# A state-space block with a routed feed-forward on one core: ScalarE's readings of the small products four units later, their banks in two chains, the skip term by transposes, and the cleared image first

## The edit

The unit numbers of nearly all small products move. ScalarE now reads each of them about four units after TensorE's program makes it, where it was one to two units. The convolution of the batch after next goes to the middle of the batch and its two halves to the two banks, `CB` and `PJ`; its SiLU and that of z go from unit 1 of the next batch to unit 14, the copies of the turned u from units 14 and 15 to units 0 and 1 of the next, the norm from unit 2 to 10. The skip term is made by ScalarE, which scales x_conv by D into `cx` (two activations of 128 by 512 per batch), and TensorE adds it by transposes in place of the diagonal product. At the start the image of B is cleared first; the load of `xT` is split in three, with the third part behind that clearing, and `sorted_tokens` is cleared at unit pair 7 of the first batch.

```diff
 
 
-PE_DT = 1
-PE_BC = 2
-PE_Z0 = 4
-PE_BTOK = 5
-PE_Z1 = 6
-PE_OUT = 10
-PE_CONV0 = 9
+PE_DT = 0
+PE_BC = 1
+PE_Z0 = 3
+PE_BTOK = 4
+PE_Z1 = 5
+PE_CONV0 = 6
+PE_CONV1 = 9
+PE_OUT = 11
 PE_UT0 = 12
 PE_UT1 = 13
-PE_CONV1 = 14
-ACT_SILU = 1
-ACT_NORM = 2
-ACT_DT = 3
-ACT_Y = 4
-ACT_EXP = 4
+ACT_UT = 0
+ACT_SKIP = 2
+ACT_DT = 4
+ACT_EXP = 5
 ACT_BC = 5
 ACT_SQ = 6
-ACT_BTOK = 7
+ACT_Y = 6
 ACT_Z0 = 7
-ACT_SQ3 = 7
+ACT_BTOK = 8
+ACT_SQ3 = 8
 ACT_Z1 = 9
+ACT_NORM = 10
 ACT_CONV0 = 11
-ACT_UT = 14
+ACT_SILU = 14
 GATE_AT = 8
-DVE_LOG = 5
-DVE_DELTA = 9
+DVE_LOG = 4
+DVE_DELTA = 8
 DVE_RES = 12
-DVE_STAT = 12
-POOL_U = 9
+DVE_STAT = 13
+POOL_U = 8
 POOL_NORM = 14
 SP_B_OUT = 4
...
         ones = sb("ones", [P, P], BF16)
         x1T = cx
+        skip_of = lambda b: sq[:, 1, :, :] if b.last else cx[:, :, :]
         key8 = sb("key8", [P, NT, NE])
         lgt = sb("lgt", [P, NT, NE])
...
                 sp.dma_start(dst, src).then_inc(s_w, 16)
 
-            sp.dma_start(xTs[:, 1:, KC - 1:KC - 1 + L], xT[:, 1:, :]).then_inc(s_xT[1], 16)
-            sp.wait_ge(s_zs, 1)
-            sp.dma_start(xs_d.rearrange("(j p) c -> p j c", p=P),
-                         zero[:, :].unsqueeze(1).to_broadcast([P, RINGS * RING, XW])).then_inc(s_zf, 16)
+            sp.dma_start(xTs[:, 1, KC - 1:KC - 1 + L], xT[:, 1, :]).then_inc(s_xT[1], 16)
+
+            def clear_sorted():
+
+                sp.wait_ge(s_zs, 1)
+                sp.dma_start(xs_d.rearrange("(j p) c -> p j c", p=P),
+                             zero[:, :].unsqueeze(1).to_broadcast([P, RINGS * RING, XW])).then_inc(s_zf, 16)
 
             def clear_diagonals():
...
 
             clear_diagonals()
+            sp.dma_start(xTs[:, 2:, KC - 1:KC - 1 + L], xT[:, 2:, :]).then_inc(s_xT[2], 16)
             load_tokens(Batch(0, 0))
             first = Batch(0, 0)
...
                     if p == SP_XTOK:
                         load_tokens(nb)
+                        if b.first:
+                            clear_sorted()
 
             def last_body(b):
...
                 if i < NH:
                     wait(pe, s_yc, NH * (b.n - 1) + h + 1)
+                    pe.wait_ge(s_xd, NH * b.n + h + 1)
                     for j in range(TT):
-                        nc.tensor.matmul(Y[:, h, j * P:(j + 1) * P], xc[:, b.par, h, j * P:(j + 1) * P],
-                                         diagd[:, h, :], start=(j == 0), stop=False)
+                        nc.tensor.matmul(Y[:, h, j * P:(j + 1) * P], skip_of(b)[:, h, j * P:(j + 1) * P],
+                                         ident[:, :], is_transpose=True, start=(j == 0), stop=False)
                 pe.wait_ge(s_hc, b.unit(i) + 1)
                 for a in range(2):
...
                         pe.wait_ge(s_zr, 2 * nb.n + 1)
                         z(nb, 1, PJ[:, :])
+                    if i in (PE_CONV0, PE_CONV0 + 1) and b.has_two_more:
+                        if i == PE_CONV0:
+                            if b.first:
+                                pe.wait_ge(s_xT[2], 16)
+                            pe.wait_ge(s_btc, nb.n + 1)
+                        conv(n2, 0, [2 * (i - PE_CONV0), 2 * (i - PE_CONV0) + 1], CB[:, :])
+                    if i in (PE_CONV1, PE_CONV1 + 1) and b.has_two_more:
+                        if i == PE_CONV1:
+                            pe.wait_ge(s_zr, 2 * nb.n + 2)
+                        conv(n2, 1, [2 * (i - PE_CONV1), 2 * (i - PE_CONV1) + 1], PJ[:, :])
                     if i in (PE_OUT, PE_OUT + 1) and not b.first:
                         if i == PE_OUT:
-                            pe.wait_ge(s_btc, nb.n + 1)
+                            if b.has_two_more:
+                                pe.wait_ge(s_cx, 2 * n2.n + 1)
+                            else:
+                                pe.wait_ge(s_btc, nb.n + 1)
                         out_proj(b.step(-1), CB, [2 * (i - PE_OUT), 2 * (i - PE_OUT) + 1])
-                    if i in (PE_CONV0, PE_CONV0 + 1) and b.has_two_more:
-                        if i == PE_CONV0:
-                            pe.wait_ge(s_zr, 2 * nb.n + 2)
-                        conv(n2, 0, [2 * (i - PE_CONV0), 2 * (i - PE_CONV0) + 1], PJ[:, :])
                     if i == PE_UT0:
                         if b.has_two_more:
-                            pe.wait_ge(s_cx, 2 * n2.n + 1)
+                            pe.wait_ge(s_cx, 2 * n2.n + 2)
                         else:
                             pe.wait_ge(s_zr, 2 * nb.n + 2)
                         turn_u(nb, 0, PJ)
                     if i == PE_UT1:
-                        pe.wait_ge(s_btc, nb.n + 1)
+                        if b.first:
+                            pe.wait_ge(s_cx, 2 * n2.n + 1)
                         wait(pe, s_oa, b.n)
                         turn_u(nb, 1, CB)
-                    if i in (PE_CONV1, PE_CONV1 + 1) and b.has_two_more:
-                        if i == PE_CONV1:
-                            pe.wait_ge(s_utc, NH * nb.n + 1)
-                        conv(n2, 1, [2 * (i - PE_CONV1), 2 * (i - PE_CONV1) + 1], PJ[:, :])
                     if b.before_last:
                         for h in range(2):
...
             nc.scalar.activation(one_silu[:, :], ident[:, 0:1], ACT.Silu)
             act.wait_ge(s_w, 144)
-            act.wait_ge(s_prep, 5)
+            act.wait_ge(s_prep, 3)
 
             def copy_conv(b, h, bank=PJ[:, :]):
                 act.wait_ge(s_conv, 2 * b.n + h + 1)
                 nc.scalar.activation(cx[:, h, :], bank, ACT.Identity, bias=cb[:, h:h + 1]).then_inc(s_cx, 1)
+
+            def skip(b):
+
+                act.wait_ge(s_xc, B if b.last else b.n + 2)
+                for h in range(NH):
+                    nc.scalar.activation(skip_of(b)[:, h, :], xc[:, b.par, h, :], ACT.Identity,
+                                         scale=dsk[:, h:h + 1]).then_inc(s_xd, 1)
 
             def silu_x(b):
...
             copy_conv(first.step(1), 0, ub_bank(1, 1))
 
+            def u_in(b, h):
+                copy_u(b, h, (PJ, CB)[h][:, :])
+
             def body(b):
                 nb, n2 = b.step(1), b.step(2)
                 for i in range(NU):
                     decay(b, i)
-                    if b.first and i == 0:
+                    if b.first and i == ACT_UT:
                         copy_u(b, 0, CB[:, :])
                         copy_u(b, 1, ub_bank(1, 0))
-                    if i == ACT_SILU:
+                    if not b.first and i in (ACT_UT, ACT_UT + 1):
+                        u_in(b, i - ACT_UT)
+                    if b.first and i == ACT_UT + 1:
                         copy_conv(nb, 1)
                         silu_x(nb)
                         silu_z(b)
-                    if i == ACT_NORM and b.has_two_before:
-                        normalize(b.step(-2))
+                    if i == ACT_SKIP:
+                        skip(b)
                     if i == ACT_DT:
                         softplus_in(nb)
-                    if i in (ACT_Y, ACT_Y + 1) and not b.first:
-                        copy_y(b.step(-1), i - ACT_Y)
                     if i == ACT_EXP:
                         softplus_exp(nb)
...
                     if i == ACT_SQ:
                         square(nb, 1)
+                    if i in (ACT_Y, ACT_Y + 1) and not b.first:
+                        copy_y(b.step(-1), i - ACT_Y)
+                    if i == ACT_SQ + 1:
                         square(nb, 2)
                     if i == ACT_Z0:
...
                     if i == ACT_Z1:
                         copy_z(nb, 1)
+                    if i == ACT_NORM and b.has_two_before:
+                        normalize(b.step(-2))
                     if i == ACT_CONV0 and b.has_two_more:
-                        copy_conv(n2, 0)
-                    if i == ACT_UT:
-                        copy_u(nb, 0, PJ[:, :])
-                    if i == ACT_UT + 1:
-                        copy_u(nb, 1, CB[:, :])
+                        act.wait_ge(s_y, b.unit(NH))
+                        copy_conv(n2, 0, CB[:, :])
+                    if i == ACT_SILU:
+                        if b.has_two_more:
+                            copy_conv(n2, 1)
+                            silu_x(n2)
+                        silu_z(nb)
                     if b.before_last:
                         early_copies(i)
...
                 for s in range(NS):
                     decay(b, s)
-                    if s == ACT_SILU:
-                        silu_z(b)
-                    if s == ACT_NORM:
+                    if s in (ACT_UT, ACT_UT + 1):
+                        u_in(b, s - ACT_UT)
+                    if s == ACT_SKIP:
+                        skip(b)
+                    if s == LAST_NORM_IN:
                         normalize(b.step(-2))
                     if s in (ACT_Y, ACT_Y + 1):
...
             last.then_inc(s_prep, 1)
             nc.vector.tensor_copy(wdtb[:, :, :], wx[:, :, 0:1].to_broadcast([P, NH, P])).then_inc(s_prep, 1)
-            for h in range(NH):
```

(11 more changed lines are left out.)

## The program it belongs to

```python
xz = x @ W_in.T;  x_in, z = split(xz)
x_conv = silu(causal_conv(x_in, conv_w) + conv_b)
ssm_in = x_conv @ W_xproj.T            # 1 column dt, 16 of B, 16 of C
delta = softplus(dt_raw @ W_dt.T + b_dt);  A = -exp(A_log)
h = exp(delta * A) * h + delta * B * x_conv      # 256 channels x 16 states, over 512 tokens
y = (sum over the states of h * C  +  x_conv * D) * silu(z)
x = layernorm(x + y @ W_out.T)
x = layernorm(x + w_top1 * gelu(x @ W1[top1]) @ W2[top1])
```

## Baseline

| what | us |
| --- | --- |
| median of 3 runs (lowest, highest) | 636.3 (634.96, 636.48) |
| the profiled execution: its own time, its span | 635.04, 633.3 |
| busy TensorE, VectorE, GpSimd, ScalarE | 531.3, 450.0, 441.6, 378.7 |
| first input product of a scan begins | 42.16 |
| from one gating (L1095) to the next, in the middle batches (237.85 to 294.06) | 56.2 |
| issue of the clearing of `sorted_tokens` (2600 KB) to its landing | 21.5 |
| granted TensorE clock, mean of the span | 0.929 |

### One profiled run, no edit

The page is one execution under the profiler, slowest core; times in us unless marked ns, Lnnn a source line. Parts: engine busy times, 40 slices in busy tenths (PEclk is TensorE's granted clock), DMA queues, the critical chain, the costliest instruction groups (busy, mean ns, idle before and its releaser), DMA issues.

```text
span 633.3 us, 13210 instructions
## 1 busy us (share of the span) xinstructions
PE 531.3 (84%) x4587; PEld 425.9 (67%) x4588; DVE 450.0 (71%) x711; ACT 378.7 (60%) x609; POOL 441.6 (70%) x299
## 2 busy tenths in 40 slices
PE   7769899899989988998999899797978620899990
PEld 4246676777767676776767676686967510799990
DVE  2337976997799599869968986999788450266662
ACT  2877558936955893596579359847440111677750
POOL 1006896878669777866976786697658677188884
PEclk9978899999999999999999999989979655799996
DMA  7964433234243323334242334325114111222210
GB/s 201 264 232 186 138 116 134 72 134 150 102 138 114 138 72 134 118 134 138 92 159 72 134 100 150 132 91 167 67 67 167 34 46 50 48 73 72 66 47 6
DMA packets 38326, 72.11 MB, mean 114 GB/s; under 512 B 13422, under 2 KB 24050, under 8 KB 35968
## 3 DMA queue, kind: packets, MB, share of 16 engines
q1 hardware_dynamic: 36000, 67.13, 32.6%
q0 software_dynamic: 2272, 4.24, 2.1%
HBM read 61.84 MB, written 9.97 MB: 113 GB/s over the span
## 4 chain that ended last, share of the span: by engine, by line
PE 32%; issue 19%; ACT 15%; DVE 14%; POOL 10%; SPq 4%; DMA 3%; DVEq 1%; ACTq 1%; POOLq 0%
PE UB L578 10%; PE Y L592 8%; DVE hs L1088 8%; POOL out_dram L1445 6%; PE PJ L513 5%; ACT da L880 5%; DVE sq L1071 4%; POOL sorted_tokens L1434 3%; SPq L402 2%; PE CB L558 2%; DMA B_diagonals<-sz 2%; ACT x L892 2%; ACT ex L834 1%; ACT relu L836 1%; ACT L880 1%
## 5 line engine op out<-in xcount | busy, mean ns | idle before, releaser
L1373 POOL TENSOR_TENSOR hc<-hs,csb 128x1024 f32<-128x1024 f32 x128 | 314.8, 2467 | 142.9 <-DVE hs L1088 84.2
L1088 DVE TENSOR_TENSOR_SCAN hs<-da,UB 128x512 f32<-128x512 f32 x256 | 294.7, 1202 | 78.5 <-ACT da L880 39.9
L578 PEld LDWEIGHTS UB<-diagb,uT 64*128 64x128 f32 x2048 | 132.0, 192 | 81.8 <-DVE hs L1088 45.1
L578 PE MATMUL UB<-diagb,uT 64*128 64x128 f32 x2048 | 156.7, 293 | 30.2 <-DVE hs L1088 24.4
L880 ACT ACTIVATE da<-delta,A 128x512 f32<-128x512 f32 x256 | 166.5, 713 | 13.8 <-DVE hs L1088 12.5
L592 PE MATMUL Y<-ident,hc 128*128 128x128 f32 x1024 | 139.7, 281 | 3.4 <-POOL hc L1373 3.4
L592 PEld LDWEIGHTS Y<-ident,hc 128*128 128x128 f32 x1024 | 112.4, 142 | 17.0 <-POOL hc L1373 3.9
L815 ACT ACTIVATE cx<-PJ,cb 128x512 f32<-128x512 f32 x14 | 9.6, 687 | 89.5 <-PE PJ L513 89.5
L513 PE MATMUL PJ<-x,wconv 128*128 (+1 forms) x112 | 55.5, 622 | 2.7 <-ACT zraw L915 2.7
L1445 POOL DMA_INDIRECT out_dram<-hs,num x39 | 40.3, 1033 | 10.9 <-issue 9.0
L1310 DVE SCALAR_TENSOR_TENSOR hs<-Y,hs 128x128 f32<-128x128 f32 x39 | 13.7, 351 | 47.5 <-PE Y L778 39.9
(11 more groups left out here) (177 smaller groups left out, 543.3 us busy)
## 6 DMA issues: line engine op xcount, KB each, us to landing
csb<-C_rows SPq DMA_DIRECT2D x64, 512.0 KB, 3.7
diagb<-B_diagonals SPq DMA_DIRECT2D x16, 1024.0 KB, 6.5
sorted_tokens<-zero SPq DMA_DIRECT2D x1, 2600.0 KB, 21.5
hs<-sorted_tokens SPq DMA_DIRECT2D x40, 65.0 KB, 1.8
B_diagonals<-sz SPq DMA_DIRECT2D x2, 1024.0 KB, 17.1
xtok<-in_x SPq DMA_DIRECT2D x8, 256.0 KB, 4.1
w_sb<-in_w SPq DMA_DIRECT2D x1, 2048.0 KB, 14.3
diagb<-in_w SPq DMA_DIRECT2D x1, 2048.0 KB, 7.8
```

Of the source, the lines that this page charges most:

```text
L578: last = nc.tensor.matmul(token_rows(b.buffer(i), r, j), uT[rows, b.par, j, h, :], diagb[rows, g, j, :, at:at + 2], start=True, stop=True)
L1088: nc.vector.tensor_tensor_scan(hs[:, i % NB4, a, :], da[:, i % NB4, a, :], UB[b.buffer(i)][:, :, :, a].rearrange("p j t -> p (j t)"), 0.0, ...
L1373: nc.gpsimd.tensor_tensor(hc[:, i % NB4, :, :], hs[:, i % NB4, :, :], csb[:, p % NCB, :, :], ALU.mult).then_inc(s_hc, 1)
```

## Forecast, written ahead of the run

TensorE was taken to set the pace in the middle batches, VectorE close behind. From 636.3 us, 9 off for the pipeline, 4.7 off for the start and 1 added were written as 621.6, said as 622 us, range 609 to 632.

## Measured

Change in run time: -0.29%.

The changed kernel took 633.96 us (median of 20 runs, 632.76 to 639.35) against 636.52 us for the kernel before on the same chips: a ratio of 0.9971, interval 0.9959 to 0.9984. That is 0.3% faster where 2.2% was forecast.

What follows compares the result with a forecast made beforehand.

Steps and rivals of the forecast that it cites:

- 636.3 - 9 - 4.7 + 1: Whole kernel: 636.3 us, less 9 for the pipeline, less 4.7 for the start, plus 1 for clearing the sorted tokens.
- About three units of slack, some 10 us, cover most of the clearing; I charge 1 us: Second batch: clearing the sorted tokens, 21.5 us to landing, stands before the C rows; slack hides all but 1 us.
- With the image cleared first, 4.7 us won: Start: the first input product, at 42.16 us before, is then bound by the turned u, copied by 37.4 us.
- the second bound of the first product: Start: once the image is cleared first, the turned u, copied by 37.4 us, bounds the first input product.
- TensorE sets the pace, 9 us won over the whole pipeline: Middle batches: TensorE's waits for input and skip products total 27.4 us; 15 stay, 9 of the other 12 are won.
- The skip by transposes: Each batch: making the skip term by transposes saves TensorE under 0.2 us; ScalarE's two added scalings fall into slack.
- Two waits of TensorE around each gating, 2.1 us, stay: Each gating: waits of 0.92 and 1.16 us come from the buffer order and remain, 15 us in 7.3 periods.
- the 15 us that the forecast set aside for these waits: Around the gatings: 2.1 us in each of 7.3 periods, 15 of 27.4 us of TensorE's waits, not won.
- the later readings leave TensorE waiting for a bank: Rival: three or four slots a batch, 0.5 us more each, some 3 us in eight batches: 640 us; slower, chance 0.08.

## Looking back

### Why the prediction was wrong

The main cause of the measured outcome: the new order won more than was hoped for, and two things that it came with gave nearly all of it back. With the clearing of the sorted tokens cut into pieces and TensorE's loop written out, the same order took 621.4 us, 15.7 us less than the kernel before beside it (637.1 us); as made, it took 634.0 us. The 12.6 us between the two are 6.0 us for C rows stuck behind one long clearing and 6.3 us for a stop of TensorE at its loop's jump back, each measured by mending it alone.

That the mended kernel took 621.4 us, next to the forecast of 622 us, is luck. The forecast's own terms, 636.3 - 9 - 4.7 + 1, come to 623.6 us and not to the 621.6 us that it wrote; its 9 us for the order were too few and its 4.7 us for the start were worth next to nothing.

**"About three units of slack, some 10 us, cover most of the clearing; I charge 1 us": the step that failed first.** The clearing of 2600 KB took 21.6 us to land, and the C rows of the second batch stood behind it in the same queue. GpSimd (which multiplies the scans by the C rows) waited 13.8 us for them, the scans 8.06 us. Cut into ten pieces of 260 KB between the loads of C rows, the same bytes left the kernel at 628.0 us, 6.0 us less. Sent whole but from ScalarE's queue, it left the kernel at 628.5 us. Slack there was: GpSimd had work for 9 us after the clearing was issued (82.87 to 92.00 us), and the buffers behind it took another 5.7 us of its wait (13.8 less 8.06). But 21.5 us to landing less the forecast's own 10 us of slack leaves 11.5 us; a charge of 1 us never followed from its numbers.

**The sum had no term for TensorE's program itself.** Between batches 3 and 4 TensorE stood 5.52 us with nothing to wait for; afterwards the 16 matmuls of an input product took 2.08 us where they take 1.19 us. With the loop written out in line, order and waits unchanged, the stop was gone and the kernel took 627.7 us. Before the change the same jump cost 0.38 us. With some 128 more instructions ahead of the loop the stop was 3.71 us where it had been 5.70 us, in one trace, so it seems to hang in part on where the loop lies. The Trainium skill, page "Runtime: NRT & Kernel Launch", section "Instruction fetch mechanics", says that code is loaded in blocks of 16 KiB, ahead in order only, and that a taken branch whose target isn't held waits for a load. The traces agree: 37 loads of some 16 KB with the loop and 34 without it. Why such a jump cost 0.38 us before and 5.52 us after stays open. That the new order caused the stop by what it put at the loop's end, short transposes in place of a convolution, remains a guess.

**"With the image cleared first, 4.7 us won": it was won and lost again.** The first input product did come 4.3 us earlier, 2.58 us of its wait still for the image. But with the old start put back, first product at 42.2 us, the first gating came at 119.6 us; with the new start and the clearing in pieces, first product at 36.7 us, it came at 119.1 us. The early start is worth 0.5 us there, and nothing in the time (628.0 and 627.8 us). With the early start TensorE waited 2.47 us and 2.88 us for ScalarE's activations of the next batch, and the granted clock from 50 to 60 us was 0.66 where it was 1.00 with the old start. The prediction looked for the second bound of the first product, not for that of the units after it.

**"TensorE sets the pace, 9 us won over the whole pipeline": right in kind, too small.** Four middle periods without a stop fell by 9.2 us, about 2 us or more each where 1.2 us was forecast. Another 6.5 us came before the first gating, where the forecast's 9 us, spread over 410 us, leave about 1.4 us (an estimate from its own numbers, for the 66 us from 60 us on): with the old start put back the first input product was as late as before (42.2 us), yet the first gating came at 119.6 us for 126.2 us. TensorE stood less in that stretch, 1.0 us for 5.1 us, and less of it ran at the low clock. VectorE's 39.9 us of waits for decays went to nothing, and that gave back little, as said, since TensorE was nearly always busy beneath them (52.72 us of 55.91 us before, 51.33 us of 53.80 us after). Two terms of the middle periods were mis-sized. The skip by transposes saved about 1 us of TensorE a batch, not under 0.2 us: 16 recorded matmuls a batch, 2.3 us, became 8, 1.4 us (17.4 us for 120 before, 10.3 us for 60 after). And TensorE's waits for ScalarE's copies of y and z, 1.4 us in the period from 294 us, went entirely; the forecast had counted those for y and not those for z. Against that a new wait came: the output projection moved one unit later and the residual didn't, so VectorE waits 2.7 us for it in each middle batch and TensorE then some 1.2 to 1.4 us for the scans.

**"Two waits of TensorE around each gating, 2.1 us, stay": the sum stayed, the place didn't.** At the gating at 294.06 us before and 293.37 us after, the first wait, 0.92 us, is gone and the second is 1.10 us for 0.87 us. With the new waits behind the residual, TensorE waited 2.5 us for the scans in the period from there where it was 1.8 us. So the 15 us that the forecast set aside for these waits were still lost, in part at another point of the batch.

**The end of the pipeline** is 2.8 us longer, from 54.84 to 57.67 us. The new wait for the output projection is in it, and more time at the low clock (granted 0.94, before 0.97). No run took it apart, and it isn't steady: three of the edited kernels took 61.2 to 62.8 us here at a granted clock of 0.84 to 0.86, three others 57.8 or 57.9 us at 0.94.

The rival, "the later readings leave TensorE waiting for a bank", with 640 us, didn't happen: in the middle periods TensorE waits for no copy any more. Its price was also off: three or four slots of 0.5 us are at most 2 us a batch, not 3. The new kernel was slowed by things that neither side of the forecast had named.

### What to carry to other kernels

A long transfer moved out of the start stands in front of whatever the same queue carries next: compare its time to landing with the work that is still covered, and cut it into pieces between the loads. An earlier start is worth only what the units behind it can use; follow the next batch's chain too. And when an engine stands after a change of order and the profile shows nothing that it waited for, look at the jumps of its program before blaming the order.

### What the runs showed of the hardware

A jump back in TensorE's program, taken once, stopped it for 0.38 us in the kernel before, 5.52 us in the kernel after, 5.11 to 5.70 us in the three runs in which only the start or the clearing was altered, and 3.71 us with the loop shifted; with the loop written out there was no stop.

One wait of TensorE set off a low clock of very different length. In the kernel after and in the run with the clearing on ScalarE's queue it waited 3.7 us for the scans at the same point of the last batch; the windows behind that wait (granted clock third from the right) show the kernel after, then the other:

```profile
437.00:447.00 10.00, 6.96 (x61) 6.37 (x62) 8.39 (x8) 3.28 (x6) 4.70 (x2) 0.83 0.21 71
447.00:457.00 10.00, 10.00 (x109) 9.25 (x107) 5.83 (x6) 4.65 (x9) 7.08 (x3) 1.00 0.19 74
```

```profile
430.00:440.00 10.00, 8.33 (x52) 7.59 (x52) 6.13 (x6) 1.86 (x4) 4.69 (x2) 0.56 0.16 52
440.00:450.00 10.00, 9.63 (x64) 9.11 (x64) 4.66 (x4) 2.67 (x6) 3.19 (x2) 0.59 0.07 25
```

In the first the matmuls ran at the lower of the two levels (1.2 and 2.4 GHz) for about 3.4 us, in the second for about 17 us, and that batch took 62.82 us against 57.67 us from gating to gating. The long stretch is no mark of that queue: the batch took 61.24 us with only the loop written out and 62.74 us with the loop shifted, and 57.8 or 57.9 us with the old start, with the clearing in pieces, and with pieces and loop mended together. What decides between the two isn't shown, so a difference of up to 5 us between two traces can come from it alone.

Waits that are met aren't free either: 256 of them ahead of the first matmul moved it by 12.8 us, some 50 ns each.
